# Attention values in four groups of units a batch, with six buffers of transposed probabilities

### What is the reference?

```python
def _attention(x, Wq, Wk, Wv, Wo):            # H = 16 heads, HD = 16
    q = (x @ Wq.T).reshape(b, s, H, HD)
    k = (x @ Wk.T).reshape(b, s, H, HD)
    v = (x @ Wv.T).reshape(b, s, H, HD)
    scores = jnp.einsum('bqhd,bkhd->bhqk', q, k) / np.sqrt(HD)
    causal = jnp.tril(jnp.ones((s, s), bool))
    scores = jnp.where(causal, scores, jnp.finfo(scores.dtype).min)
    probs = jax.nn.softmax(scores, axis=-1)
    out = jnp.einsum('bhqk,bkhd->bqhd', probs, v).reshape(b, s, d)
    return out @ Wo.T
...
mod = MOD_SCALE * jnp.tanh(attn @ A)
gate = silu(h @ W_in_base.T + mod * (h @ A) @ B)
return residual + (gate * (h @ W_up_base.T)) @ W_down.T
```

### Which lines change?

Values are worked out in four groups of units, (0, 1), (2, 3), (4, 5, 6, 7) and (8, 9, 10, 11), each in the place four units behind its last unit, instead of in eight groups (one for each of units 0 to 3, one for each pair of the rest). ScalarE's copy goes through six buffers instead of four: the four of probT, and the tensors ssm and b_wo, which nothing reads any more by then.

```diff
-        UNITS, PVS = GROUPS + 2 * GROUPS, 2 * GROUPS
-        PROBS, PROBTS, BEHIND = 4, 4, 3
+        UNITS = GROUPS + 2 * GROUPS
+        PROBS, PROBTS, BEHIND = 4, 6, 3
+        TOGETHER = [(0, 1), (2, 3), (4, 5, 6, 7), (8, 9, 10, 11)]
+        PVS = len(TOGETHER)
         nmx, sums, rec = (sb(n, [P, UNITS, 4]) for n in ("nmx", "sums", "rec"))
-        prob, probT = sb("prob", [P, PROBS, 512]), sb("probT", [P, PROBTS, 4, P])
+        prob, probT = sb("prob", [P, PROBS, 512]), sb("probT", [P, 4, 4, P])
+        probTs = [probT[:, n] for n in range(4)] + [t[:].rearrange("p k (j q) -> p (k j) q", q=P) for t in (ssm, b_wo)]
...
-            def values(b, u):
-                pe.wait_ge(S["b_pT_out"], b * UNITS + u + 1)
-                if u == 0:
+            def narrow_values(u):
+                for j, (g, eh, par) in enumerate(unit_heads(u)):
+                    mm = pe.matmul(bank[j * PAIR:(j + 1) * PAIR, 3, 0:P], v1[:, 0, eh * 8 + 2 * g + par, :],
+                                   probTs[u % PROBTS][:, j, :], start=(g == 0), stop=(g == GROUPS - 1))
+                return mm
+
+            def wide_values(u):
+                both = [(v, h, *at) for v in (u, u + 1) for h, at in enumerate(unit_heads(v))]
+                for kt in range(TT):
+                    for j, (v, h, g, eh, par) in enumerate(both):
+                        mm = pe.matmul(bank[j * PAIR:(j + 1) * PAIR, 3, P:L], v1[:, kt, eh * 8 + 2 * g + par, :],
+                                       probTs[v % PROBTS][:, 2 * h + kt, :], start=(g == 0 and kt == 0),
+                                       stop=(g == GROUPS - 1 and kt == TT - 1))
+                return mm
+
+            def values(b, units):
+                pe.wait_ge(S["b_pT_out"], b * UNITS + units[-1] + 1)
+                if units[0] == 0:
                     pe.wait_ge(S["b_v_out"], b + 1)
-                if u < GROUPS:
-                    ...
+                if units[0] < GROUPS:
+                    for u in units:
+                        mm = narrow_values(u)
                 else:
-                    ...
+                    for u in units[::2]:
+                        mm = wide_values(u)
                 mm.then_inc(S["b_pv"], 1)
...
-                    if 0 <= used < GROUPS or used > GROUPS and used % 2 == 1:
-                        values(b, used)
+                    for units in TOGETHER:
+                        if used == units[-1]:
+                            values(b, units)
...
-                        need(act, "b_pv", b * PVS + pvs_of(turned - PROBTS))
-                        act.activation(probT[:, turned % PROBTS, :, :], bank[:, 2, :].rearrange("p (j q) -> p j q", j=4), ACT.Copy
+                        if turned >= PROBTS:
+                            act.wait_ge(S["b_pv"], b * PVS + pvs_of(turned - PROBTS))
+                        act.activation(probTs[turned % PROBTS], bank[:, 2, :].rearrange("p (j q) -> p j q", j=4), ACT.Copy
                                        ).then_inc(S["b_pT_out"], 1)
...
             def pvs_of(u):
-                return u + 1 if u < GROUPS else GROUPS + (u - GROUPS) // 2 + 1
+                return 1 + [u in units for units in TOGETHER].index(True)
```

More of the change, by code:

```diff
@@ L904, in values @@
+            def values(b, units):
+                pe.wait_ge(S["b_pT_out"], b * UNITS + units[-1] + 1)
+                if units[0] == 0:
                     pe.wait_ge(S["b_v_out"], b + 1)
-                if u < GROUPS:
-                    for j, (g, eh, par) in enumerate(unit_heads(u)):
-                        mm = pe.matmul(bank[j * PAIR:(j + 1) * PAIR, 3, 0:P], v1[:, 0, eh * 8 + 2 * g + par, :],
-                                       probT[:, u % PROBTS, j, :], start=(g == 0), stop=(g == GROUPS - 1))
-                else:
[L910 to L915, removed]
+                if units[0] < GROUPS:
+                    for u in units:
+                        mm = narrow_values(u)
+                else:
+                    for u in units[::2]:
+                        mm = wide_values(u)
```

### Where does the old version spend its time?

How to read it: one execution, slowest core, us unless ns; L and a number is a source line. 1 busy time by engine, 2 the same in 40 slices (tenths; PEclk the granted TensorE clock), 3 DMA queues, 4 the chain that set the end, 5 groups by cost and what they waited for, 6 DMA issues and landing times. The chain is left out here.

```text
span 1034.5 us, 20988 instructions
## 1 busy us (share of the span) xinstructions
PE 967.6 (94%) x6481; PEld 799.2 (77%) x6481; DVE 608.1 (59%) x2176; ACT 338.7 (33%) x1038; POOL 456.8 (44%) x516
## 2 busy tenths in 40 slices
PE   7988999999999999999999899868999999999986
PEld 6766887877877877877887677647888888888865
DVE  4745466676676676666676546644555555555266
ACT  1244263264264264263263362101111111111243
POOL 1132152283283283283283371541566656656622
PEclk9999999999999999999999999888999999999999
DMA  9597790510510510510510510159869697878296
GB/s 360 192 277 136 203 263 10 133 38 23 137 37 21 137 37 21 137 38 20 128 43 17 129 52 11 64 211 317 335 205 351 211 311 232 295 229 304 85 347 219
DMA packets 103271, 163.28 MB, mean 158 GB/s; under 512 B 26961, under 2 KB 77106, under 8 KB 101042
## 3 DMA queue, kind: packets, MB, share of 16 engines
q1 hardware_dynamic: 85746, 113.31, 37.9%
q0 software_dynamic: 12288, 33.96, 8.7%
q10 hardware_dynamic: 5184, 15.36, 4.1%
HBM read 139.32 MB, written 61.87 MB: 194 GB/s over the span
## 5 line engine op out<-in xcount | busy, mean ns | idle before, releaser
L1282 ACT ACTIVATE prob<-bank,nmx 128x128 f32<-128x128 f32 (+1 forms) x256 | 104.9, 432 | 63.5 <-DVE nmx L1587 63.4
L641 POOL TENSOR_TENSOR prob<-prob,rec 128x512 f32<-128x512 f32 x96 | 99.3, 1041 | 40.8 <-DVE rec L1593 40.0
L673 POOL DMA_INDIRECT x_rows<-x_copy,desti x84 | 85.8, 1021 | 18.3 <-issue 18.3
L1587 DVE TENSOR_REDUCE nmx<-bank 128x2 f32<-128x512 f32 (+1 forms) x96 | 65.1, 685 | 46.6 <-PE bank L889 45.9
L1275 ACT ACTIVATE probT<-bank 128x512 f32<-128x512 f32 x96 | 58.0, 604 | 56.6 <-PE bank L749 55.8
L749 PE MATMUL bank<-cst,prob 128*128 128x128 f32 x384 | 60.6, 282 | 10.3 <-POOL prob L641 6.0
L663 POOL TENSOR_TENSOR products<-z,products 128x512 bf16<-128x512 f32 x8 | 9.2, 1155 | 136.6 <-ACT products L1263 136.6
L949 PE MATMUL bank<-h2T,w_up 128*128 128x256 f32 x256 | 66.4, 382 | 0.0
L951 PE MATMUL bank<-h2T,w_in 128*128 128x256 f32 x256 | 65.7, 379 | 0.0
L749 PEld LDWEIGHTS bank<-cst,prob 128*128 128x128 f32 x384 | 44.4, 145 | 20.2 <-POOL prob L641 10.1
L1282 ACT ACTIVATION_READ_ACCUMULATOR prob<-bank,nmx 128x1 f32 x256 | 55.8, 218 | 0.0
(11 more groups left out here) (445 smaller groups left out, 2500.9 us busy)
## 6 DMA issues: line engine op xcount, KB each, us to landing
w_in<-in_e_w SPq DMA_DIRECT2D x20, 448.0 KB
w_up<-in_e_w SPq DMA_DIRECT2D x20, 448.0 KB
w_down<-in_e_w SPq DMA_DIRECT2D x20, 448.0 KB
products<-in_e_w SPq DMA_DIRECT2D x20, 448.0 KB
prob<-in_e_w SPq DMA_DIRECT2D x20, 448.0 KB
probT<-in_e_w SPq DMA_DIRECT2D x20, 448.0 KB
actT<-in_e_w SPq DMA_DIRECT2D x20, 448.0 KB
x_rows<-sgt SPq DMA_DIRECT2D x1, 8320.0 KB, 28.9
```

What stands on the lines that cost most here:

```text
L641: pool.tensor_tensor(p, p, r, ALU.mult).then_inc(S["b_scaled"], 1)
L673: pool.indirect_dma_start(x_rows, bass.IndirectOffsetOnAxis(ap=desti[:, n:n + 1].bitcast(U32), axis=0), rows[:, n // TOPK, :], None).then_ ...
L1282: i = act.activation(prob[:, u % PROBS, h * w:(h + 1) * w], psum(u % 2, h * w, (h + 1) * w), ACT.Exp, bias=nmx[:, u, h:h + 1], accum_out=s ...
L1587: dve.tensor_reduce(nmx[:, u, 0:512 // w], bank[:, u % 2, :].rearrange("p (h k) -> p h k", k=w), AX, ALU.max, negate=True).then_inc(S["b_m ...
```

### What were the times without the change?

| | |
|---|---|
| runs of before | 1074.71, 1084.31, 1090.21 us; median 1084.31 us |
| profiled execution: span | 1034.5 us (its own time is not given; the span counts from the first to the last instruction) |
| TensorE matmul busy | 967.6 us, 94% |
| VectorE, ScalarE, GpSimd busy | 608.1, 338.7, 456.8 us |
| TensorE in 285 to 360 us (one stretch of the loop) | 73.07 us busy of 75.00 |
| values matmuls (lines 907 and 913) | 768 records, 272 to 285 ns median each |

### Faster or slower?

The kernel now needs 1.2% more time.

The changed kernel takes 1093.94 us (median of four runs, 1091.67 to 1098.67); the kernel before took 1084.95 us beside it (1074.71 to 1090.21, four runs too). The ratio is 1.0124 with a 95% interval of 1.0076 to 1.0173: a loss of about 1.2%, clear of noise, 9 us by the medians and 13 us by the ratio.

What follows compares the result with a forecast made beforehand. TensorE was taken to bound the steady part; +0.88 us a batch in seven batches and +0.44 us in one summed to 6.6 us, taken as +5 us: 1089 us predicted, range 1078 to 1098 us.

Steps and rivals of the forecast that it cites:

- Four groups fewer remove about 0.6 us of TensorE's time a batch: Attention of a batch: four values groups fewer save TensorE about 0.6 us in fixed parts of 0.14 us; no matmul goes away.
- what is saved ahead of the wait on GpSimd only lengthens this wait: Before unit 8's transposes, which wait 1.08 us for GpSimd's scaling: savings from groups of units 0, 2 and 4, 5 win nothing.
- The group behind that wait grows by 0.44 us: Values group for units 4 to 7, behind the wait for GpSimd's scaling: 32 records instead of 16, 0.44 us more.
- Taking a group out ahead of the transposes of unit 11 wins nothing: Group for units 8 and 9 leaves; the next transposes already wait 0.28 us for ScalarE's eviction, which grows: no gain.
- The last group grows by 0.44 us ahead of the gated MLP: Last values group takes 16 records from units 8 and 9: 0.44 us more ahead of the gated MLP, where TensorE limits.
- The sum is 0.88 us a turn, in seven batches: Attention in the seven batches with this interleave: the growth of two values groups sums to +0.88 us a batch.
- The six buffers bring no new wait: ScalarE's copies through six buffers: no new wait, as each group stands well ahead of the eviction that reuses its buffer.
- The batch without the wait on GpSimd loses 0.44 us: The one batch without the wait on GpSimd: +0.44 us instead of the +0.88 us of the seven others.
- Small losses may be taken up by other waits, so +5 us instead of 6.6: Whole kernel: the summed loss of 6.6 us was lowered to +5 us, as other waits may take up small losses.

### Why was the prediction right in the main mechanism and wrong in its size?

The main cause of the slower time (1093.94 against 1084.95 us, ratio 1.0124) is the merging of the wide values groups, those of units 4 to 7 and 8 to 11, into two of 32 matmul records: it moves TensorE's work from places where TensorE waited anyway to places where nothing is waited for. With these two merges alone, and the narrow units one by one, a turn of the loop takes 78.97 us, the same as with the whole change, against 77.56 us before and 77.68 us with the six buffers alone. The times agree: with these two merges alone the kernel takes 1098.47 us against 1081.77 us for before (ratio 1.0142), and with the narrow units merged and the wide groups left in pairs 1081.84 us against 1085.01 us (ratio 0.9952, 0.9909 to 0.9995).

- *Four groups fewer remove about 0.6 us of TensorE's time a batch, but what is saved ahead of the wait on GpSimd only lengthens this wait.* Right in effect, wrong in the wait. The transposes of unit 8 start 32.10 us after the start of the turn, with the change and with the six buffers alone, and wait 1.10 us in both. What was saved went into waits ahead of that, above all 0.56 us for ScalarE's copy ahead of the transposes of unit 7. With the narrow units merged or not, behind the same wide groups, the turn is 78.97 us both times.
- *The group behind that wait grows by 0.44 us.* Held: the shared expert's second step, the eight matmul records right behind the group, starts 0.43 us later in the turn than with the six buffers alone.
- *Taking a group out ahead of the transposes of unit 11 wins nothing, since they wait for ScalarE's copy out of their one PSUM bank.* Held: the wait went from 0.28 to 0.86 us. *The last group grows by 0.44 us ahead of the gated MLP.* Held: the delay against six buffers alone goes from 0.86 to 1.30 us across it.
- *The sum is 0.88 us a turn, in seven batches.* Too small; this is the step that failed. Measured are 1.41 us (mean of three turns), of which the six buffers have 0.12 us and the two groups 0.87 us. The missing part is a term that the sum did not have: ScalarE's tanh for the shared expert's second step starts 0.48 us after the semaphore it waits for, VectorE's product follows late, and TensorE's third step waits 0.54 us for it. That is 0.43 us a turn. The traces show it in each of the four kernels looked at whose values are grouped anew (0.44 to 0.76 us), also with the narrow units alone merged, and neither in the kernel before nor with six buffers alone. What makes ScalarE late was not settled; 12 more instructions ahead of it did not move it. The count of turns was wrong the other way: only five turns lost 1.3 to 1.7 us, the second batch's lost 0.25 us, and the last batch's, 1.0 us shorter in one pair of traces and 3.8 us longer in the other, can't be told.
- *The six buffers bring no new wait.* No wait on a buffer is seen. Alone they cost 0.12 us a turn and 1.0020 in time, an interval of 0.9985 to 1.0054.
- *The batch without the wait on GpSimd loses 0.44 us.* No loss is seen in the first batch. From its first scores to its attention end it takes 29.13 against 30.43 us, and 30.38 against 30.47 us in the two kernels without the experts' loop. What it gains stays open, as the granted clock over it was 0.92 to 0.95 with the low stretches at different places.
- *Small losses may be taken up by other waits, so +5 us instead of 6.6.* No row stood behind this, and it went the wrong way: with the experts' loop left out of both kernels the change costs 8.4 us (769.69 against 761.30 us, four runs each, ranges apart). That the whole kernel's time lay inside the range of 1078 to 1098 us is owed to a range made wide for the spread of the times before; +5 us was well under the measured 9 to 13 us.

By the seventh attention end the changed kernel is 5.8 to 5.9 us behind, an earlier first attention end (by 1.5 us) counted in. The last batch's turn, where TensorE idles most and its granted clock falls, adds the most uncertain part of the 8.4 us. Whether the rest up to 13 us arises in the experts' loop stays open: the interval of the ratio begins at 8 us and so allows for none, and from the first expert product to the end the changed kernel took 380.5 us and the one with six buffers alone 378.5 us.

The Trainium skill's page "TensorEngine Tiling (Array Packing)", section "Key Properties", says that changing the tiling mode drains TensorE. This case's traces agree, at a small price: four transposes of the same length hold TensorE for 0.43 us where a 128-column step follows (379.43 to 379.86 after) and for 0.53 us where a 32-column group follows (396.79 to 397.32 before). Fewer groups do save that; here the saving fell into waits.

### What carries over to other kernels?

Here a values group among waits was free, and so was its change to 32 columns; before groups are merged, ask at each old and new place what ends the next wait there. Leave groups apart where they fill the time of a copy out of a single PSUM bank: with the group gone, the wait for that copy grew from 0.28 to 0.86 us. A delay of half a microsecond on ScalarE reached TensorE almost in full here (0.48 us late on ScalarE, 0.43 us on TensorE), since their round (TensorE, ScalarE, VectorE, TensorE) had almost no slack, so look for such rounds behind the place that a change moves.

### What did the runs show of the hardware?

The experts' loop runs in two ways. In the profiled execution of before TensorE has no gap from 720 to 980 us; after, it has. Both rows are busy times over that stretch, before first:

```profile
720.00:980.00 260.00, 259.83 (x2133) 222.95 (x2132) 132.23 (x594) 40.51 (x95) 160.04 (x197) 1.00 0.76 259
```

```profile
720.00:980.00 260.00, 240.91 (x1844) 200.07 (x1843) 115.31 (x528) 29.79 (x64) 133.41 (x165) 0.94 0.70 231
```

After, 1844 matmul records pass in the time of 2133. The kernel before with six buffers alone has the same slower loop: 241.32 us busy, 1824 records and a granted clock of 0.93 over this stretch. In some places TensorE issues matmuls some 0.7 us apart with nothing to wait for, as here in the timeline after:

```profile
744.79 0.31 PE L1193 MATMUL bank<-b_wvo,inv 128*64 128x128 f32 x1 [0.82 <-issue]
745.50 0.27 PE L1193 MATMUL bank<-b_wvo,inv 128*64 128x128 f32 x1 [0.40 <-issue]
746.23 0.46 PE L1204 MATMUL bank<-w_in,kc 48*128 48x256 f32 x1 [0.46 <-issue]
```

The stretch of these gaps and the one behind it, as busy times:

```profile
744.00:749.00 5.00, 1.79 (x5) 0.74 (x5) 1.64 (x13) 0.00 (x0) 2.89 (x3) 1.00 0.61 235
749.00:753.00 4.00, 3.91 (x12) 2.77 (x13) 0.44 (x1) 0.87 (x2) 0.00 (x0) 0.57 0.49 135
```

The clock is still at full speed while the matmuls stand apart and falls behind them, so the gaps are not made by the low clock. The timed executions of before had mean clocks of 0.957 to 0.969 where the profiled one had 0.982, which speaks for such gaps in the usual runs of both kernels; that they are worth the 40 to 56 us between those spans and the 1034.5 us of the profiled one is inferred, as no trace of such a run of before was taken. What makes TensorE issue so far apart stays open. A low clock also came after idle time: after the wait of 2.27 us in the last batch's turn, in the changed kernel with the experts' loop left out, the granted clock was 0.54 over 618 to 622 us, which is nearly all at the lower of the two levels, 1.2 GHz, and eight matmul records of the shared expert took 3.62 instead of 1.99 us. After the wait of 1.71 us at that place in the kernel before with that loop left out it stayed at full speed (1.00 over 612 to 622 us). The Trainium skill's page "TensorE: Matmul & The Clock Gate", section "What's actually happening", has the clock at 1.2 or 2.4 GHz by how busy TensorE has lately been; the stretch after the longer wait agrees.
